# A block attention kernel: the reciprocals of the softmax sums spread by DMA through device memory instead of by matmuls, and q and k spread by four transfers each

## What was changed

The reciprocals stay in float32 in `rc`, one half of it for each half batch. SyncE stores that half to a scratch tensor `kept` in device memory (128 rows of 512 bytes) and loads it back into `rbs`, each head's 2 KB sixteen times over, once for each of its channels. VectorE multiplies `On` by `rbs`, later in its order than before. The matmuls `rb0` and `rb1` go, and the split with them; only the very last half batch keeps them. Channels of q and k are reordered in the weights so that the four slots of `Qz` and `Kz` are rows with a stride of four: four transfers replace eight, for each of them. The order of VectorE in a body changes as shown. The remaining edits write batch numbers as plain integers and count the uses of the two `misc` banks in a table.

```diff
-PLACE = {0: ["M", "k0", "k1", "rb1"], 1: ["A", "q0", "S", "q1", "V0"], 2: ["QA", "wo0", "rb0", "V1", "PM"],
+PLACE = {0: ["M", "k0", "k1"], 1: ["A", "q0", "S", "q1", "V0"], 2: ["QA", "wo0", "V1", "PM"],
          3: ["y0", "wo1", "y1"]}
...
-        rc = sb("rc", [C, 2 * CH])
+        rc = sb("rc", [C, 2, 2 * CH])
+        rbs = sb("rbs", [C, 2, HALF])
+        kept = nc.dram_tensor("kept", (2 * C, 2 * CH), F32, kind="Internal").ap()
...
+            def keep_recips(at, j):
+                past(sp, rden_done, at, 2, 0, j + 1)
+                sp.dma_start(kept[C * j:C * j + C], rc[:, j]).then_inc(rc_kept[j], 16)
+
+            def load_recips(at, j):
+                past(sp, rc_kept[j], at, 16, 0, 16)
+                rows = kept[C * j:C * j + C].rearrange("(h r) q -> h (r q)", r=D)[:, 0:HALF]
+                sp.dma_start(rbs[:, j], rows[:, None, :].to_broadcast([H, D, HALF])).then_inc(rb_in[j], 16)
...
+                if back:
+                    keep_recips(before(at), 1)
...
                     load_turned(at.b(1))
+                if back:
+                    load_recips(before(at), 1)
...
-                        for h in range(H):
-                            sp.dma_start(Kz[n][D * h:D * h + D, h % HR, :], kb[D * h:D * h + D, :]).then_inc(k_spread[n], 16)
+                        for h in range(HR):
+                            sp.dma_start(Kz[n][h::HR, h, :], kb[h::HR, :]).then_inc(k_spread[n], 16)
...
-                    evicted(sp, fr(at), "q1")
-                    for h in range(H):
-                        sp.dma_start(Qz[n][D * h:D * h + D, h % HR, :], qs[D * h:D * h + D, :]).then_inc(q_spread[n], 16)
+                if at.b() >= 0:
+                    keep_recips(at, 0)
+                if has_front(at):
+                    evicted(sp, at, "q1")
+                    for h in range(HR):
+                        sp.dma_start(Qz[n][h::HR, h, :], qs[h::HR, :]).then_inc(q_spread[n], 16)
+                if at.b() >= 0:
+                    load_recips(at, 0)
...
-                nc.vector.reciprocal(rc[:], DN[:, 0:2 * CH]).then_inc(rden_done, 1)
-                past(dve, rden_done, at, 2, 0, j + 1)
-                nc.vector.tensor_copy(rch[:], rc[:]).then_inc(rc_high, 1)
-                past(dve, rc_high, at, 2, 0, j + 1)
-                nc.vector.scalar_tensor_tensor(out=rcs[:], in0=as32(rch[:]), scalar=lower, in1=rc[:], op0=ALU.mult,
+                nc.vector.reciprocal(rc[:, j], DN[:, 0:2 * CH]).then_inc(rden_done, 1)
...
-                src = take(dve, body_at, f"rb{j}")
                 past(dve, raw_out, at, 2, 0, j + 1)
-                nc.vector.tensor_tensor(On[:, j], On[:, j], src[:], ALU.mult).then_inc(out_sem(body_at, f"rb{j}"), 1)
+                past(dve, rb_in[j], at, 16, 0, 16)
+                nc.vector.tensor_tensor(On[:, j], On[:, j], rbs[:, j], ALU.mult).then_inc(normalised, 1)
...
@@ VectorE, the body of a batch @@
                 if back:
                     recips(before(at), 1)
                 maxima(at, 1)
-                if back:
-                    normalise(before(at), 1, at)
                 if more:
                     mask_rows(at)
                 if back and at.b(-2) >= 0:
                     norm(before(at))
-                if back:
-                    high_od(before(at), 1, at)
+                maxima(at, 2)
                 if back and at.b(-2) >= 0:
                     scale_out(before(at))
-                maxima(at, 2)
                 layer0(at, "S")
+                if back:
+                    normalise(before(at), 1)
                 layer0(at, "turn")
+                if back:
+                    high_od(before(at), 1)
+                recips(at, 0)
                 if more:
                     front(at, "V0")
-                recips(at, 0)
                 if back:
                     tail(at, 0)
-                normalise(at, 0, at)
                 maxima(at, 3)
                 if more:
                     front(at, "V1")
                 layer0(at, "PM")
+                normalise(at, 0)
                 if not is_last(at):
-                    high_od(at, 0, at)
+                    high_od(at, 0)
...
@@ kernel: the channels of q and k @@
+    mixed = row.reshape(RG, HR, D).transpose(0, 2, 1).reshape(C)
+    order = np.concatenate([mixed, C + mixed, 2 * C + row])
```

More of the change, by code:

```diff
@@ L35, with names_of @@
 FRONT = ["q0", "q1", "k0", "k1", "V0", "V1"]
-BACK = ["rb1", "wo0", "wo1"]
-FIRST_BODY = [name for name in ORDER if name not in BACK]
-LAST_BODY = [name for name in ORDER if name not in FRONT]
+BACK = ["wo0", "wo1"]
 END = ["wo0", "rb1", "wo1"]
-USES = len(ORDER)
+OUTS = {}
 FIRST = 3 * C + 2 * D + CH + 2 * CH + HR + 4
 THIRD = C + 4 * C + 4
+def names_of(b):
+    if b < 0:
+        return FRONT
+    if b == B:
+        return END
+    return [name for name in ORDER if not (b == 0 and name in BACK) and not (b == B - 1 and name in FRONT)]
 def program(nc, x, g, xT, gT, mask, mask_ck, w_first, w_second, w_third, wo, b_v, out):
@@ L156, in program @@
         raw_out = sem("raw_out")
+        rc_kept, rb_in = [sem("rc_kept0"), sem("rc_kept1")], [sem("rb_in0"), sem("rb_in1")]
+        normalised = sem("normalised")
         rden_done, rc_high, rc_split = sem("rden_done"), sem("rc_high"), sem("rc_split")
@@ L166, in program, with __init__ @@
         class At:
-            def __init__(self, i, par):
-                self.i, self.par = i, par
+            def __init__(self, b):
+                self.n, self.par = b, b % 2
             def b(self, shift=0):
[L172 to L178, removed]
-        def past(eng, s, at, per, shift, extra):
-            if at.fixed() and per * at.b(shift) + extra <= 0:
-                return
-            eng.wait_ge(s, at.i * (2 * per) + (per * (at.par + shift) + extra))
@@ L186, in use @@
-        def use(at, name):
[L188 to L201, removed]
@@ L203, in wait_use @@
-        def wait_use(eng, sems, at, name, back):
[L204 to L207, removed]
+                return self.n + shift
+        def past(eng, s, at, per, shift, extra):
+            if per * at.b(shift) + extra > 0:
+                eng.wait_ge(s, per * at.b(shift) + extra)
+        uses, counts = {}, [[0, 0] for _ in misc]
+        for b in range(-1, B + 1):
+            for name in names_of(b):
+                bank = len(uses) % len(misc)
+                uses[b, name] = (bank, *counts[bank])
+                counts[bank][0] += 1
+                counts[bank][1] += OUTS.get(name, 1)
@@ L209, in take @@
+        def use(at, name):
+            return uses[at.b(), name]
+        def wait_use(eng, sems, at, name, back):
+            bank, made, out = use(at, name)
+            if sems is misc_ready:
+                eng.wait_ge(sems[bank], made + 1)
+            elif out + back * OUTS.get(name, 1) > 0:
+                eng.wait_ge(sems[bank], out + back * OUTS.get(name, 1))
         def take(eng, at, name):
@@ L224, in ready_sem @@
             return misc_ready[use(at, name)[0]]
[L226 to L230, removed]
+        START, LAST = At(-1), At(B)
         def nxt(at):
@@ L238, in batches @@
             for b in range(B):
-                body(At(b // 2, b % 2))
-            body(None)
+                body(At(b))
+            body(LAST)
         def has_front(at):
-            return at is START or not (at.fixed() and at.b() == B - 1)
+            return at.b() < B - 1
         def is_last(at):
-            return at.fixed() and at.b() == B - 1
-        def is_b(at, b):
-            return at.fixed() and at.b() == b
+            return at.b() == B - 1
         def following(at):
-            return At(at.i, 1) if at.par == 0 else At(at.i + 1, 0)
+            return At(at.b(1))
         def before(at):
-            if is_b(at, 0):
-                return START
-            return At(at.i, 0) if at.par == 1 else At(at.i + (-1), 1)
+            return At(at.b(-1))
         def ahead(at, s):
@@ L262, in wait_spread @@
         def wait_spread(eng, sems, at):
-            eng.wait_ge(sems[at.par], at.i * (16 * H) + 16 * H)
+            eng.wait_ge(sems[at.par], (at.b() // 2 + 1) * (16 * HR))
         def wait_k(eng, at):
-            if is_b(at, 0):
+            if at.b() == 0:
                 eng.wait_ge(k_first, HR)
             else:
-                eng.wait_ge(k_spread[at.par], (at.i + at.par) * (16 * H))
+                eng.wait_ge(k_spread[at.par], (at.b() // 2 + at.par) * (16 * HR))
         def as32(t):
@@ L318, in body @@
             def body(at):
-                if at is None:
+                if at.b() == B:
                     store(LAST)
@@ L324, in body @@
                 n = nxt(at)
-                more = at is START or at.b(2) < B
-                back = at is not START and at.b() > 0
-                if at is not START and has_front(at):
+                more = at.b() < 0 or at.b(2) < B
+                back = at.b() >= 0 and at.b() > 0
+                if back:
```

(120 more changed lines are left out.)

29 lines of the change are left out of this document (14 added, 15 removed).

## What the kernel has to compute

```python
# layer 0: attention over channels (16 x 16 blocks per head), both ways, added up
x = layer0(x, g)                                   # [16, 128, 1024]
# layer 1: 8 heads of 16 channels, attention within chunks of 64 tokens, q = k = v = g
q, k, v = split(g.T @ W_in.T + b_in)               # [batch, 16 chunks, 64, 8, 16]
scores = einsum('bnqhd,bnkhd->bnhqk', q, k) / sqrt(16) + where(mask > 0, 0, -1e9)
attn = softmax(scores, axis=-1)
out = einsum('bnhqk,bnkhd->bnqhd', attn, v) @ W_out.T + b_out
out = out.T * mask + x
return (out - mean) * rsqrt(var + 1e-5)            # over the tokens of a channel
```

## Baseline

| what | value |
|---|---|
| time, median of 3 runs | 485.58 us |
| profiled execution: its own time, its span | 485.16 us, 483.4 us |
| PE busy | 449.1 us (93%) |
| DVE busy | 360.6 us (75%) |
| ACT, POOL busy | 249.6 us (52%), 263.0 us (54%) |
| chain that ended last | PE 66%, DVE 17%, ACT 7%, issue 7%, DMA 2% |
| hardware DMA queue | 64.37 MB, 46.3% of 16 engines |
| TensorE clock granted, mean | 0.985 of full speed |

### Its profile

One profiled execution on the slowest core, in us unless ns is written; L12 is line 12 of the kernel. 1 busy time (PEld: TensorE's weight loads), 2 busy tenths in 40 slices (PEclk: granted clock), 3 DMA queues, 4 the chain that ended last, 5 costly groups with the idle time before them and its releaser, 6 DMA issues.

```text
span 483.4 us, 19997 instructions
## 1 busy us (share of the span) xinstructions
PE 449.1 (93%) x8602; PEld 332.0 (69%) x8602; DVE 360.6 (75%) x640; ACT 249.6 (52%) x579; POOL 263.0 (54%) x261
## 2 busy tenths in 40 slices
PE   5799999999999999999999999999999999999972
PEld 2677767777676776767677676777777677777640
DVE  8748577867778786787878777787877778676745
ACT  6374736456373555727445473645647364564420
POOL 6526455573754657375464746546474654746331
PEclk9899999999999999999999999999999999999995
DMA  6744345463644545364454546554354555433112
GB/s 207 229 135 111 113 90 178 106 181 118 152 165 99 177 105 167 128 152 165 104 178 94 155 146 131 188 105 179 94 151 150 129 185 113 176 91 111 47 45 87
DMA packets 22839, 65.64 MB, mean 136 GB/s; under 512 B 5664, under 2 KB 6048, under 8 KB 22752
## 3 DMA queue, kind: packets, MB, share of 16 engines
q1 hardware_dynamic: 22752, 64.37, 46.3%
HBM read 43.64 MB, written 8.39 MB: 108 GB/s over the span
## 4 chain that ended last, share of the span: by engine, by line
PE 66%; DVE 17%; ACT 7%; issue 7%; DMA 2%; POOL 1%; DVEq 0%; POOLq 0%; ACTq 0%; SPq 0%
PE sc L882 10%; PE misc L781 7%; PE misc L791 6%; PE misc L816 6%; PE pv L904 5%; PE sc L890 5%; PE misc L783 5%; PE misc L782 5%; DVE Vz L656 4%; PE dn L915 4%; DVE nmx L671 4%; PE misc L837 3%; DVE WYh L642 3%; ACT PT L511 3%; PE misc L924 2%
## 5 line engine op out<-in xcount | busy, mean ns | idle before, releaser
L384 POOL TENSOR_TENSOR mex<-nmx,i2b 128x512 bf16<-128x512 bf16 x128 | 130.7, 1043 | 157.3 <-DVE nmx L671 157.3
L511 ACT ACTIVATE PT<-sc,nb 128x256 f32<-128x256 f32 x256 | 107.5, 477 | 154.4 <-PE sc L890 154.4
L671 DVE TENSOR_REDUCE nmx<-mx 128x8 bf16<-128x512 f32 x128 | 81.9, 680 | 6.4 <-PE mx L872 6.4
L882 PE MATMUL sc<-Qz,ks 64*64 64x128 f32 x2048 | 71.4, 277 | 2.0 <-DVE nmx L671 2.0
L882 PEld LDWEIGHTS sc<-Qz,ks 64*64 64x64 f32 x2048 | 55.8, 134 | 14.7 <-issue 12.5
L656 DVE TENSOR_TENSOR Vz<-misc,bv 64x512 f32<-64x512 f32 x64 | 43.3, 677 | 0.5
L904 PEld LDWEIGHTS pv<-PT,Vz 128*32 128x32 f32 x2048 | 31.6, 109 | 16.7 <-issue 11.7
L282 POOL TENSOR_TENSOR Gl<-G,Gh 128x512 fp32r<-128x512 f32 x30 | 37.5, 1272 | 9.4 <-DVE Gh L700 9.4
L904 PE MATMUL pv<-PT,Vz 128*32 128x64 f32 x2048 | 42.0, 222 | 0.0
L578 DVE SCALAR_TENSOR_TENSOR R<-misc,first,maskb 128x512 f32<-128x512 f32 x30 | 22.5, 751 | 25.5 <-PE misc L783 25.5
L837 PEld LDWEIGHTS misc<-first,G 128*64 128x64 f32 x1024 | 32.4, 138 | 12.2 <-DVE Ssb L626 5.5
(11 more groups left out here) (105 smaller groups left out, 854.4 us busy)
## 6 DMA issues: line engine op xcount, KB each, us to landing
G<-g_in SPq DMA_DIRECT2D x16, 512.0 KB, 4.0
XT<-xT_in SPq DMA_DIRECT2D x16, 512.0 KB, 3.6
GT<-gT_in SPq DMA_DIRECT2D x16, 512.0 KB, 4.6
Qz<-qs SPq DMA_DIRECT2D x128, 64.0 KB, 2.4
X<-x_in SPq DMA_DIRECT2D x16, 512.0 KB, 4.8
maskb<-mask_in SPq DMA_DIRECT2D x16, 512.0 KB, 4.4
y_out<-R SPq DMA_DIRECT2D x15, 512.0 KB, 2.7
Kz<-kb SPq DMA_DIRECT2D x120, 32.0 KB, 2.3
```

Of the source, the lines that this page charges most:

```text
L384: nc.gpsimd.tensor_tensor(mex[:, n % 2, r], nmx[:, n % 2, r, :, None].to_broadcast([C, 2 * HR, CH]), i2b[:, None, :].to_broadcast([C, 2 * ...
L511: nc.scalar.activation(PT[:, n % 2, c].rearrange("p (r a) q -> p r (a q)", r=RG), SC[:, :, C * c:C * c + C], ACT.Exp, bias=col).then_inc(e ...
L671: nc.vector.tensor_reduce(nmx[:, n % 2, r, :], MX[r][:].rearrange("p (h k) -> p h k", k=CH), AX_X, ALU.max, negate=True).then_inc(mx_taken, 1)
L882: pe.matmul(SC[o, r, C * c:C * c + C], ks[k, par, tokens(s, c)], slots(Qz[par][k, :, tokens(s, c)], e), start=(c == 0), stop=False, skip_g ...
```

## On the chip

Change in run time: -0.79%.

The changed kernel takes 481.21 us, the median of 4 runs (480.13 to 482.40), where the kernel before takes 485.47 us (485.23 to 485.91, 4 runs). The ratio is 0.9921 with a 95% interval of 0.9902 to 0.9940: faster by 4.3 us, a sixth of the 25.6 us that the prediction of 460 us stood for, and outside its range of 451 to 471 us. The profiled execution took 480.13 us.

A forecast was written before the change was run, and what follows sets the result against it. PE, 93% busy, was taken to bound the kernel, with VectorE pricing stage 2. 1.17 and 0.68 us make 1.85 us in 15 batches, 27.8 us, less about 2 us for other waits: 460 us, range 451 to 471 us.

The forecast's parts named there:

- removing the matmuls of stage 0: End of stage 0: rb1's four matmuls (0.66 us) and PE's wait for the bank of ks (0.51 us) go, 1.17 us a batch.
- the load may come a microsecond late: First half (rb0), stage 2: its load may land a microsecond late, since VectorE has slack behind WYl.
- stage 2 would give 0.68 us per batch: Stage 2: the multiplication of On leaves VectorE's order ahead of WYl, which y0 waits for, 0.68 us a batch.
- the 2 us that the prediction took off for waits elsewhere: Whole kernel: about 2 us taken off the 27.8 us gain for waits that surface elsewhere.
- the strongest way to end slower: Round trip behind big loads, some 3 us late for VectorE ahead of PE's transpose, every batch: about 503 us; slower 0.05.
- The second half's trip through memory: For rb1, store, wait behind XT and GT, and load have some 10 us before the multiplication, an estimated 8 or 9 used.
- the queue's issuing would get shorter: DMA queue: the halved number of q and k transfers shortens its issuing; no size given.

## Afterwards

### Why the prediction was wrong

The main cause: the load that brings back the reciprocals of each batch's first half landed late (VectorE's multiplication by them started 0.96 us after the product y0 in the mean), VectorE stood waiting for it ahead of the next batch's maxima, and behind those GpSimd's chain and PE's product k1 came late, k1 by 0.80 us. That gave back the whole gain of stage 0. With the load read from sixteen rows instead of eight, nothing else changed, the kernel took 466.69 us instead of 481.21.

**That removing the matmuls of stage 0 would give 1.17 us per batch: the mechanism was right, the size was not, and the gain was lost again.** The prediction added 0.66 us for the four matmuls and 0.51 us for PE's wait for the eviction of k. That wait is in the row of the weight loads (PEld), as the waits of the kernel before have it (who waited for whom, us in total, times, the longest):

```profile
PEld misc L924 <- ACT ks L468: 7.1, 14, 0.5
```

PE itself was then busy with k1: its last product there starts at 249.05 us for 0.39 us, the broadcast at 249.52 us. PE's own gap was 0.08 us. In the kernels that do not lose the gain again, the products with V start 0.75 us earlier, and 0.66 + 0.08 = 0.74. The remaining 0.43 us in 15 batches, 6.5 us, was never there. The Trainium skill's page "TensorE: Matmul & The Clock Gate", in the section "Architectural detail: the array is 16× 32×32, not 1× 128×128", says that PE's queue can pull weight loads ahead of matmuls still running; the trace of the kernel before agrees, since the weight load of the second product of y0 starts at 239.00 us, inside the first product, which starts at 238.93 us and takes 0.47 us.

**That the load may come a microsecond late because behind WYl VectorE has slack: this step failed.** VectorE did have time, and the load was about as late as forecast: the multiplication, which the change moves behind VectorE's last step for the product y0 (`WYl`), started 0.96 us after y0 on average. But the slack was read from VectorE alone. In VectorE's order the maxima of the next batch stood behind that wait, GpSimd's `mex`, `Odl`, `R` and `Gl` behind the maxima, and k1 behind `Gl`. Before, that chain had 1.14 us of slack at its end (`Gl` ended 8.51 us after y0, k1 started at 9.65) and 0.63 us inside it, in which GpSimd waited for VectorE's cast of G ahead of `Gl`. The wait for the load (1.14 us in a batch whose multiplication started 0.99 us after y0), the multiplication of 0.69 us now ahead of the maxima, and the cast behind it made the maxima 1.92 us later and `Gl` 1.88 us later. The 0.63 us absorbed next to nothing, because GpSimd's operations, run later, grew by 0.62 us (7.19 to 7.81 us in the mean), most of it in the one, `Odl` or `R`, that now started inside the cast of G (1.72 us instead of 1.27). An estimate from these numbers: without that growth `Gl` would have ended about 0.6 us earlier, and k1 would have come some 0.2 us late instead of 0.80. No run took the growth away by itself; it came with the delay, also where the delay was made without any transfer. k1 then started 0.80 us later, and the products with V 0.15 us later than before instead of 0.75 us earlier: 0.90 us lost per batch, 13.5 us in 15. Three runs show it from three sides. With the maxima moved ahead of the multiplication, all transfers kept, the kernel took 466.58 us. With the multiplication in its place but by a tile of ones, without waiting for the load that was still made, it took 465.95 us: the wait, and not the place in the order, is what overran the slack. And the kernel before, without any such transfer, lost 7.8 us when a write of 1.76 us on VectorE at that place made the maxima 2.13 us later.

**Why the load was late.** It took 5.2 us (median of twelve batches) from issue to its last semaphore update. Each such load gave nine updates, one after 1.1 us and eight when data had landed, where a store gave sixteen: its outermost dimension had eight rows. Read as sixteen rows it gave sixteen updates and took 3.5 us, and the kernel 466.69 us. The page "DMA: Bandwidth & Descriptors" of the Trainium skill says in its section "Rules for kernel authors" that an outermost dimension smaller than 16 confines a transfer to at most so many DMA engines; the update counts and the time agree. That this could be read from the diff and was not is part of the miss: the prediction gave the load no time of its own.

The traces point to two more things, and no run changed either. The load of G goes out right behind this load: in the last two batches of the changed kernel, which have no such load of G (the last has no transfers of q and k either), the same eight-row load took 3.7 and 3.8 us. And SyncE issues this load behind the four transfers of q: in those twelve batches the store had landed (1.9 us after its issue, the median) 1.2 us in the mean before the load was issued, and the load's issue began about 0.05 us after the issue of the last transfer of q each time. So the queue's order, and not the store, held the load there.

**That stage 2 would give 0.68 us per batch, the time of the multiplication that leaves VectorE's chain ahead of y0: right in mechanism, 0.40 measured.** The multiplication did leave VectorE's chain ahead of `WYl`, and y0 is still released by `WYl`. But VectorE now takes the reciprocals ahead of `V0`, so `V0`'s PSUM bank came free later and the output product that takes it started 0.55 us after QA instead of 0.37. With `V0` put first again, in the kernel with the maxima first, the stretch from QA (the first product of stage 2) to y0 shrank from 6.95 to 6.64 us, but the total time did not change (466.40 us), because the reciprocals and their load then came later. This 0.28 us in 15 batches is another 4.2 us in all.

**The sum.** 27.8 us forecast (before the 2 us that the prediction took off for waits elsewhere), less 6.5 for the wait that was the weight loads', less 4.2 in stage 2, leaves 17.1 us, or 468 us; the kernels in which the load no longer holds the chain measured 466 to 467 us, and the 1 to 2 us between are not accounted for. From there to 481 us it is the late load. That side was in the prediction as the strongest way to end slower, but for the second half, ahead of the transpose, and with 3 us in every batch; it happened to the first half, and cost 0.90 us a batch. The second half's trip through memory, put at 8 or 9 of some 10 us, took 8.6 to 10.4 us from the end of the reciprocals to the load's last update, and VectorE waited for it once, 0.9 us.

**That the queue's issuing would get shorter** held: four transfers of q are issued in 2.7 us a batch (from 7.16 to 4.43 us before y0) where eight took 5.6 us. No run undid it alone, so what it is worth in time is not known.

### What to carry to other kernels

When an operation is replaced by a transfer, follow what stands *behind* the new wait in the waiting engine's order, on to the engines that it feeds, and take the slack at the end of that chain; the engine's own idle time says nothing of it. Look at the outermost dimension of a broadcast load before counting on its time: here the same 256 KB, with another load beside it, took 5.2 us from eight rows and 3.5 us from sixteen, and the difference was 14.5 us of the kernel. An idle time in the row of the weight loads is PE's own only as far as the row of the matmuls is idle too.

### What the runs showed of the hardware

A GpSimd operation that started while VectorE was casting G took a third longer. In the changed kernel nine of thirty `Odl` and four of thirty `R` did so: each took 1.71 to 1.73 us instead of 1.26 to 1.29 us and ended 1.12 to 1.14 us after the cast. A GpSimd operation that was already running when the cast started kept its time, and there the cast was the longer one: 0.69 us with no GpSimd operation beside it, 0.69 to 1.73 us otherwise, its end 0.55 or 0.56 us after that operation's end. In the kernel with the load from sixteen rows thirteen `Odl` overlapped the cast as well, but had started first, and all thirty took 1.26 to 1.28 us. So the order of the two starts goes with the length, and not the overlap alone. The page "SBUF — State Buffer" of the Trainium skill speaks, in its section "SBUF: two separate sides", of a port pair that VectorE and GpSimd lock for whole instructions, on certain conditions, and that goes to whichever starts first. The traces fit that, and no run isolated it. By itself the growth does not decide the time: in the kernels that took 466 to 467 us `R` grew in the same way (1.47 us in the mean against 1.28 before).
